# Down products eight groups behind in the mixture of experts, and unread products in the attention's first and last slots

### What is the reference?

```python
def mixture(x, router, gate, up, down, sgate, sup, sdown):   # all tokens flat: 2048 x 128
    probs = softmax(x @ router)                              # 16 experts
    p, i = top_k(probs, 2)                                   # the second layer divides p by its sum
    coeff = sum(one_hot(i, 16) * p[..., None], axis=1)       # 2048 x 16
    out = (silu(x @ sgate) * (x @ sup)) @ sdown              # shared expert, width 128
    for e in range(16):                                      # width 64 in layer 0, 32 in layer 1
        out += (silu(x @ gate[e]) * (x @ up[e]) * coeff[:, e:e + 1]) @ down[e]
    return out

for layer in (0, 1):
    h = layernorm(x) * (1 + ca) + sa
    x = x + ga * mixer[layer](h)                             # Mamba-2, then attention
    h = layernorm(x) * (1 + cb) + sb
    x = x + gb * mixture(h, *weights[layer])
```

### Which lines change?

The change has two parts. In the mixture the down product of step k, and the coefficient product that it reads, now come eight steps behind the gate and up products, with ten buffers for the inner tile in place of three. Only the first unit is transposed ahead of the steps; the transpositions of the other units, the logits (in batches of one, one and two units) and the coefficients are put among the steps. One transfer broadcasts the coefficients of a whole group, where there was one for each expert, and each pair of groups has its own semaphore, where each half of the groups had one. GpSimd normalises 12 of the 16 chunks in place of 8. The unread products at the start of the mixture are 3 of 512 columns in place of 10 of 128. In the attention one unread product of 512 columns stands ahead of the first slot, and one of 256 columns in each of the first seven slots and of the last twelve (65 to 76).

```diff
-    BUFS, WARM = 3, 10
-    HALF = CHUNKS // 2
-    BATCHES = (slice(0, HALF), slice(HALF, CHUNKS))
+    N = UNITS * G
+    LAG, WARM = 8, 3
+    BUFS = LAG + 2
+    BATCHES = ((0,), (1,), (2, 3))
+    TURN_AT, LOGITS_AT = {1: 2, 2: 4, 3: 6}, (1, 6, 11)
+    chunks = lambda k: slice(BATCHES[k][0] * UC, (BATCHES[k][-1] + 1) * UC)
+    ORDER_M = [(kind, x) for k, units in enumerate(BATCHES) for kind, x in (("L", k), *(("C", u) for u in units))]
...
-    s_cb = [[sem(f"cb{p}_{h}") for h in range(2)] for p in range(2)]
+    s_cb = [[sem(f"cb{p}_{h}") for h in range(R // 2)] for p in range(2)]
...
-                for i in range(mo.per):
-                    sp.dma_start(cb[u % 2][i * mo.f:(i + 1) * mo.f, j, :],
-                                 rows[u, mo.per * j + i, :].partition_broadcast(mo.f)
-                                 ).then_inc(s_cb[u % 2][2 * j // R], 16)
+                src = rows[u, mo.per * j:mo.per * (j + 1), None, :].to_broadcast([mo.per, mo.f, UNIT])
+                sp.dma_start(cb[u % 2][:, j, :], src).then_inc(s_cb[u % 2][j // 2], 16)
...
-        for k, own in enumerate(BATCHES):
+        for k, own in enumerate((slice(0, UC), slice(UC, CHUNKS))):
             g.wait_ge(s_var, k + 1)
             nc.gpsimd.tensor_tensor(rstd[:, own], var[:, own], shared.mhalf[:, own], ALU.pow).then_inc(s_rstd, 1)
         g.wait_ge(s_rstd, 2)
-        for c in range(HALF, CHUNKS):
+        for c in range(UC, CHUNKS):
...
+        def logits(k):
+
+            need(pe, pm_r, TURN_M["L", k])
+            for u in BATCHES[k]:
+                pe.wait_ge(xt_r, u + 1)
+                for c in range(UC):
+                    i = (u - BATCHES[k][0]) * UC + c
+                    ins = pe.matmul(PM[:, i * EXPERTS:(i + 1) * EXPERTS], hT[:, u, c * P:(c + 1) * P],
+                                    mo.router[:], start=True, stop=True)
+            ins.then_inc(pm_w, 1)
...
-            pe.matmul(PAcc[k % 2][:, 0:P], shared.ident[:], shared.ident[:], start=True, stop=True)
+            pe.matmul(PAcc[k % 2][:], shared.ident[:], shared.x_tok[:, 0:UC, :], start=True, stop=True)
         turned(0)
-        turned(1)
-        logits(0)
-        logits(1)
-        gate_up(0)
-        gate_up(1)
-        for k in range(UNITS * G):
-            if k == 0:
-                coefficients(0)
-            elif k in (1, 2):
-                turned(k + 1)
-            if k >= 1:
-                down(k - 1)
-                gate_up(k + 1)
-            if k == 1:
-                coefficients(1)
-            elif k in (3, 4):
-                logits(k - 1)
-            elif k in (8, 9):
-                coefficients(k - 6)
+        for k in range(N + LAG):
+            if k < N:
+                gate_up(k)
+            if k >= LAG:
+                down(k - LAG)
+            for u in range(1, UNITS):
+                if k == TURN_AT[u]:
+                    turned(u)
+            for b, units in enumerate(BATCHES):
+                at = k - LOGITS_AT[b]
+                if at == 0:
+                    logits(b)
+                if 0 <= at - 4 < len(units):
+                    coefficients(units[at - 4])
             i = k - (UNITS - 1) * G
-            if i >= 0 and pr is not None:
+            if 0 <= i < G and pr is not None:
                 if i == 0:
                     pe.wait_ge(pm_r, len(TURN_M))
                 pr.start_tensor(pe, PM, i)
-        down(UNITS * G - 1)
...
-        shifted(1)
-        exponentials(0)
-        for k in range(UNITS * G):
+        for k in range(N):
             silu(k)
-            if k < 2:
-                turned_coefficients(k)
-            if k in (1, 2):
-                shifted(k + 1)
-            elif k == 6:
-                exponentials(1)
-            elif k in (8, 9):
-                turned_coefficients(k - 6)
+            for u in range(1, UNITS):
+                if k == TURN_AT[u]:
+                    shifted(u)
+            for b, units in enumerate(BATCHES):
+                at = k - LOGITS_AT[b]
+                if at == 1:
+                    exponentials(b)
+                if 0 <= at - 4 < len(units):
+                    turned_coefficients(units[at - 4])
...
-        def mix(k):
-
-            u, g, b, t = k // G, ORDER[k % G], k % 2, it[k % BUFS]
+        def product(k):
+
+            b, t = k % 2, it[k % BUFS]
             v.wait_ge(up_w, k + 1)
             v.wait_ge(gate_r, k + 1)
             need(v, s_down, k - BUFS + 1)
             V.tensor_tensor(t[:], sg[b][:], PUp[b][:], ALU.mult).then_inc(up_r, 1)
+
+        def mix(k):
+
+            u, g, t = k // G, ORDER[k % G], it[k % BUFS]
             v.wait_ge(up_r, k + 1)
             if g == R:
+                need(v, s_mix, k)
                 v.sem_inc(s_mix, 1)
             else:
-                v.wait_ge(s_cb[u % 2][2 * g // R], 16 * mo.per * R // 2 * (u // 2 + 1))
+                v.wait_ge(s_cb[u % 2][g // 2], 32 * (u // 2 + 1))
                 V.tensor_tensor(t[:], t[:], cb[u % 2][:, g, :], ALU.mult).then_inc(s_mix, 1)
...
-        stats(BATCHES[0])
+        stats(slice(0, UC))
         V.tensor_scalar(shift[:, 0, :], mo.mod[:, 4, :], 1.0, None, ALU.add)
         V.tensor_scalar(shift[:, 1, :], mo.mod[:, 3, :], 0.0, None, ALU.add).then_inc(s_mod, 1)
         v.wait_ge(s_rstd, 1)
-        for c in range(HALF):
+        for c in range(UC):
             ins = V.tensor_scalar(xn[:, c, :], shared.x_tok[:, c, :], bna[:, c, 0:1], rstd[:, c:c + 1],
                                   ALU.subtract, ALU.mult)
-            if c % UC == UC - 1:
-                ins.then_inc(s_xn, 1)
-        stats(BATCHES[1])
+        ins.then_inc(s_xn, 1)
+        stats(slice(UC, CHUNKS))
         v.wait_ge(shared.s_w2, 16 * shared.late)
-        route(0)
-        places(0)
-        weights(0)
-        for k in range(UNITS * G):
-            mix(k)
-            u, i = k // G, k % G
-            if i == 0 and u >= 1:
-                add(u - 1)
-            if k == 4:
-                route(1)
-            elif k == 5:
-                places(1)
-            elif k == 6:
-                weights(1)
-            if u == UNITS - 1 and pr is not None:
+        for k in range(N + LAG):
+            if k < N:
+                product(k)
+            if k >= LAG - 1 and k - LAG + 1 < N:
+                mix(k - LAG + 1)
+            done = k - LAG
+            if done >= G and done % G == 0:
+                add(done // G - 1)
+            for b, units in enumerate(BATCHES):
+                at = k - LOGITS_AT[b]
+                if at == 0:
+                    route(b)
+                elif at == 1:
+                    places(b)
+                elif at == 2:
+                    weights(b)
+            i = k - (UNITS - 1) * G
+            if 0 <= i < G and pr is not None:
                 pr.start_vector(v, PM, i)
         add(UNITS - 1)
 
@@ -2045,8 +2044,18 @@
             else:
                 pr.project(pe, PX, XP[u][slot], slot)
 
+        def warm(bk, cols):
+
+            pe.matmul(bk[:, 0:cols], shared.ident[:], shared.bc[5][:].rearrange("p b d -> p (b d)")[:, 0:cols],
+                      start=True, stop=True)
+
+        warm(PO, 512)
         pe.wait_ge(s_mz, 1)
         for p in range(SLOTS):
+            if p < LEAD + 2:
+                warm(PO, 256)
+            elif 2 * p >= HEADS_ALL + 2:
+                warm(PN[0], 256)
             if (now := out_of(p)) is not None:
                 out_turn(*now)
             if (now := proj_of(p)) is not None:
```

More of the change, by code:

```diff
@@ L1438, in mixture @@
     res = sb(f"{tag}_res", [P, UC, DM])
-    TURN_M = {key: i for i, key in enumerate((("L", 0), ("C", 0), ("C", 1), ("L", 1), ("C", 2), ("C", 3)))}
+    TURN_M = {key: i for i, key in enumerate(ORDER_M)}
     block = ctx.enter_context(nc.Block())
@@ L1494, in turned @@
             ins.then_inc(xt_w, 1)
[L1496 to L1506, removed]
+        def logits(k):
[7 more added lines that the diff above has]
+            ins.then_inc(pm_w, 1)
         def coefficients(u):
-            pe.wait_ge(s_oh, u // 2 + 1)
+            pe.wait_ge(s_oh, next(k for k, units in enumerate(BATCHES) if u in units) + 1)
             need(pe, pm_r, TURN_M["C", u])
@@ L1516, in gate_up @@
         def gate_up(k):
-            if k >= UNITS * G:
-                return
             u, g, b = k // G, ORDER[k % G], k % 2
@@ L1578, in exponentials @@
         def exponentials(k):
-            own = BATCHES[k]
+            own = chunks(k)
             act.wait_ge(s_lg, k + 1)
```

### What does the profiler show before the change?

The page is one execution under the profiler, slowest core; times in us unless marked ns, Lnnn a source line. Parts: engine busy times, 40 slices in busy tenths (PEclk is TensorE's granted clock), DMA queues, the critical chain, the costliest instruction groups (busy, mean ns, idle before and its releaser), DMA issues. The chain is left out here.

```text
span 876.7 us, 15814 instructions
## 1 busy us (share of the span) xinstructions
PE 719.4 (82%) x5477; PEld 451.7 (52%) x5477; DVE 607.1 (69%) x1504; ACT 482.8 (55%) x953; POOL 317.5 (36%) x407
## 2 busy tenths in 40 slices
PE   3277699898988988999745599997889898878887
PEld 3245355555555555555425356654455555545555
DVE  1666888899998989889984355665566666634455
ACT  2166788888888888887631222221455665543321
POOL 2527565555665555555553600024303020004000
PEclk8589999999999999999985799998799999997899
DMA  5301020000010000000000233300000000000222
GB/s 134 147 2 27 7 47 17 6 2 3 17 30 8 2 3 3 2 1 2 3 1 0 90 107 100 96 1 1 0 3 1 1 2 1 1 2 21 79 64 85
DMA packets 33337, 24.56 MB, mean 28 GB/s; under 512 B 17469, under 2 KB 25178, under 8 KB 33258
## 3 DMA queue, kind: packets, MB, share of 16 engines
q1 hardware_dynamic: 30746, 22.75, 9.1%
q10 hardware_dynamic: 2512, 0.79, 0.4%
HBM read 19.73 MB, written 1.31 MB: 24 GB/s over the span
## 5 line engine op out<-in xcount | busy, mean ns | idle before, releaser
L601 PE MATMUL bank<-hnT,wi_all 128*128 128x512 f32 x192 | 119.5, 709 | 20.4 <-DVE cv L1186 9.0
L2128 DVE TENSOR_REDUCE mx<-bank 128x2 f32<-128x512 f32 x128 | 83.8, 687 | 56.7 <-PE bank L1988 56.7
L1186 DVE SCALAR_TENSOR_TENSOR cv<-bank,par,cv 128x510 f32<-128x510 f32 x144 | 107.1, 744 | 15.5 <-ACT cv L908 11.9
L1216 DVE SCALAR_TENSOR_TENSOR eb<-eb,Gs 128x512 f32<-128x512 f32 x128 | 99.1, 796 | 7.3 <-POOL Gs L420 4.5
L2081 ACT ACTIVATE Pt<-bank 128x512 f32<-128x512 f32 x128 | 69.5, 595 | 52.6 <-PE bank L2002 52.5
L1988 PE MATMUL bank<-km,q 32*128 32x256 f32 x512 | 77.6, 420 | 21.0 <-ACT Pt L2081 14.0
L1596 ACT ACTIVATE f_sg<-bank 128x512 f32<-128x512 f32 x56 | 33.5, 598 | 103.1 <-PE bank L1524 99.8
L993 ACT ACTIVATE eb<-bank 128x512 f32<-128x512 f32 x128 | 74.6, 598 | 18.3 <-PE bank L722 17.0
L1533 PEld LDWEIGHTS bank<-moe_down,f_it 128*128 128x128 f32 x448 | 58.9, 198 | 40.5 <-DVE f_it L1688 24.6
L1682 DVE TENSOR_TENSOR f_it<-f_sg,bank 128x512 f32<-128x512 f32 x56 | 38.4, 685 | 59.3 <-PE bank L1524 47.8
L453 POOL TENSOR_TENSOR cv<-cv,prod 128x255 f32<-128x255 f32 (+2 forms) x96 | 73.9, 789 | 8.1 <-ACT cv L908 5.5
(11 more groups left out here) (238 smaller groups left out, 1467.0 us busy)
## 6 DMA issues: line engine op xcount, KB each, us to landing
f_cb<-f_rows SPq DMA_DIRECT2D x64, 128.0 KB, 3.0
f_cb<-f_rows SPq DMA_DIRECT2D x64, 64.0 KB, 2.1
cdiag<-negsel SPq DMA_DIRECT2D x8, 256.0 KB, 2.5
cdiag<-cTs SPq DMA_DIRECT2D x128, 3.0 KB
wi_all<-in_W_in SPq DMA_DIRECT2D x1, 1164.0 KB, 9.9
x_tok<-in_x SPq DMA_DIRECT2D x4, 256.0 KB, 14.6
out_x<-x_tok SPq DMA_DIRECT2D x4, 256.0 KB, 2.4
wo_all<-in_W_out SPq DMA_DIRECT2D x1, 512.0 KB, 7.9
```

The costliest lines, as they stand in the source:

```text
L601: pe.matmul(bk[:], wi_all[:, layer(m), off:off + P], hnT[m % 2][:], start=True, stop=True).then_inc(w, 1)
L1186: ins = V.scalar_tensor_tensor(acc[:, :, s:], src[:, :, :SEQ - s], par[:, layer(m), j:j + 1], acc[:, :, s:], ALU.mult, ALU.add)
L1216: V.scalar_tensor_tensor(e[:], e[:], 1.0, Gs[n % 2][:, i // 2, None, :].to_broadcast([P, 4, CHUNK]), ALU.min, ALU.mult).then_inc(s_M, 1)
L2128: V.tensor_reduce(mx[s][:, :, col], PN[H % NB][:].rearrange("p (c t) -> p c t", c=2), AX.X, ALU.max).then_inc(n_r[H % NB], 1)
```

### How fast was the old version?

| what | us |
|---|---|
| median of 3 runs (877.03 to 878.31) | 877.26 |
| the profiled execution, its own time | 878.47 |
| its span | 876.7 |
| PE busy / DVE busy / ACT busy / POOL busy in the span | 719.4 / 607.1 / 482.8 / 317.5 |

### What was predicted before the run?

The prediction took TensorE to bound the mixture's steady steps and the coefficients its first steps. From 877.3 us it took 13 (mixture 0), 14 (mixture 1) and 3 (attention), about 847; it predicted 848 us, range 839 to 860.

### Faster or slower?

New time over old: 1.0995, so slower.

The changed kernel takes 965.42 us (median of 4 runs, 963.37 to 968.02) against 877.78 us for the kernel before on the same chip: a ratio of 1.0995 with a 95% interval of 1.096 to 1.103. I had forecast 848 us and faster; it is about 88 us slower. The profiled execution took 966.1 us, its span is 964.4 us.

The account below looks back on a forecast made before the run.

Parts of the forecast that it names:

- 3 us of waits left (VectorE's routing, the first broadcast): In mixture 0, the sum's allowance for TensorE's remaining waits, beside 2.5 us for the clock's rise.
- The sum: The whole kernel's forecast: 877.3 us less 13 for mixture 0, 14 for mixture 1 and 3 for the attention, about 847.
- Mixture 0 bound by TensorE, with eight steps ahead to fill the first wait, ending near 590.5 us: Mixture 0: 36 steps of 2.61 us, early gate and up products filling a 6.53 us wait; about 13 us less.
- About 14 us from mixture 1: Mixture 1: 20 steps, 52.2 us, starting near 794.5 us, its last down product ending at 858.7 us instead of 872.6.
- 4 us from the unread products in the attention's first slots, less 1 us in its last: Attention: unread products lift the clock, saving up to 1 us in each of some six slots; last slots delayed.
- The strongest case for a slower kernel, 886 us: Coefficient waits move later, VectorE's routing stalls gate and up products, unread products lengthen 19 slots; chance of slower 0.04.

### Why was the prediction wrong?

The main cause of the measured outcome is one line that the prediction took for free: the merged broadcast of the coefficients. Its source begins with the experts of a group, a dimension of two in mixture 0 and of four in mixture 1, and by the share of the DMA engines that were busy such a transfer ran on about as many of the 16. The DMA share during the broadcasts of mixture 0 was 0.13 and the rate 50 GB/s, where it had been 0.56 and 178 GB/s before. A unit's 2.1 MB then followed the last unit's after about 44.7 us, four units took about 179 us, longer than the whole stage of before (120.6 us); VectorE waited 97.5 us for coefficients and not 18.6, and mixture 0 ended at 681.4 us and not at 603.3. That is 78 of the 88 us; the attention adds 6 and mixture 1 adds 3. Three runs show it. The old transfers put back into the changed kernel: 865.1 us. The merged transfers alone put into the kernel before: 963.8 us, the whole loss without any of the rest; mixture 0 then ended at 685.5 us, so with slow transfers the order of the steps made a difference of 4 us. One merged transfer for each group as in the change, with only the source's two outer dimensions turned, so that the outermost counts 64 or 32 (the coefficients of a group's experts then alternate over the partitions, which are no longer the right values): 853.2 us, with a share of 0.87 and 289 GB/s.

The Trainium skill, page "DMA: Bandwidth & Descriptors", section "Why a DMA increments its semaphore by 16 and not by 1", has the rule: the engines of a transfer are the largest number up to 16 that divides the slowest dimension (other than one) of both sides. The measured shares agree: 0.13 of 16 for two, 0.87 for 64. Rates agree as well, as 512 KB took 10.5 us with two experts to a group and 5.8 us with four.

Point by point:

- **"3 us of waits left (VectorE's routing, the first broadcast)" in mixture 0.** This is the step that failed. The sum had no row for the merged transfer and put its waits at a part of 3 us. TensorE waited 65.0 us for the coefficient products in mixture 0 (8.3 us before), and 81.1 us in both mixtures together (16.9 before). Behind many of these waits the granted clock was lower: the eight matmuls of a down product took 2.07 to 2.08 us behind waits of 8.26, 4.19 and 5.04 us, and 1.05 us in the steady steps. In the stretches of the broadcasts of mixture 0 the mean clock was 0.62 to 0.81, against 1.00 in the steady steps before.
- **Mixture 0 bound by TensorE, with eight steps ahead to fill the first wait, ending near 590.5 us.** Right in its mechanism once the transfers are not slow, and 3 us too good in its size: with the outer dimensions turned the stage ended at 593.1 us and with the old transfers at 593.4, some 10 us sooner than before and not 13. The first wait for a coefficient product fell from 6.53 to 1.2 us. The first gate product came at 479.7 to 480.4 us where 480 had been forecast (at 483.6 us in the run without the attention's unread products, an edit that lies behind this stage). With the dimensions turned TensorE's waits within the stage were 6.3 us and not 3: 3.5 us for coefficient products, 2.2 of them before the last down products, 1.9 us for GpSimd's normalisation of the attention's input and 0.9 us for ScalarE.
- **About 14 us from mixture 1.** From the attention's last product to the last down product it took 86.0 us before, and 71.8 us with the outer dimensions turned, 14.2 us less. That the sum fits so well is in part luck: it had 3.5 us from an earlier first gate product and 10.4 us from the steps, and it was 5.3 and 8.9 us. With the old transfers it took 80.1 us: sixteen issues for each unit, 0.46 us apart, put the last broadcast 9 us later than four did (848.4 against 839.6 us), and the last down products waited for it. So fewer transfers are worth having here; only their form was the fault. In the changed kernel the stage took 89.2 us.
- **4 us from the unread products in the attention's first slots, less 1 us in its last.** With the old transfers, a kernel with these products and one without them can be compared. With them a first slot took 2.0 us in place of 2.95, at a mean clock of 0.89 in the first slots against 0.50, and from its first scores on the attention took 177.3 us against 181.0. But the sum had no term for the unread product of 512 columns, which put the first scores off by 1.8 us: from the end of mixture 0 to the attention's last product it was 182.5 against 184.4 us (183.4 before), so 1.9 us were left of the 3. In the changed kernel, behind the waits, the clock stayed at 0.50 from 684 to 704 us in spite of the unread products, a slot took 3.16 us, and the same stretch took 189.7 us, against 184.4 us with the merged transfers alone in the kernel before, which has no unread products. There the products cost what they were to save. In the kernel's time the gain was not seen: 865.1 us with them, 866.1 us without.
- **The strongest case for a slower kernel, 886 us**, had the wait for the coefficients move to later steps, and the trace shows such waits through all of mixture 0. But it put its time on VectorE's routing and longer slots and not on the transfers; it had the right sign without the cause that the runs show, and was 79 us short.

With the outer dimensions turned the kernel takes 853.2 us, where 848 had been forecast: the rest of the sum was some 5 us too good.

### What carries over to other kernels?

Whoever merges transfers must read which dimension comes first in the new access pattern, and not only count transfers and bytes: here two or four experts in front cost 112 us against 64 or 32 copies in front, at the same size and count. In a profile the sign is a DMA share that stays at a flat small fraction (0.13, two of sixteen) while an engine waits for that transfer. And a term such as "the first broadcast" in a sum needs its own row: a transfer that the change rewrites has no duration in the trace of before.

### What did the runs show of the hardware that was not expected?

A slow transfer also holds up the queue that issues it. In mixture 0 of the changed kernel one issue of the merged broadcast took 0.5 us at first and up to 5.9 us (median 5.1 us); with the dimensions turned, at the same size and count, it took 0.5 to 0.6 us throughout. So the next unit's 32 KB of coefficients, issued at 528.5 us behind it, let its broadcast begin only at 542.7 us; from issue to landing such a transfer took up to 14.3 us, where the longest was 3.6 us before.

The same unread products brought TensorE's clock back within a few microseconds in one kernel and not in the other. With the old transfers the last seven down products of mixture 0 ran for 6.5 us at a granted clock of 1.00, and TensorE then stood idle for 2.7 us. With the first unread products the clock fell, to 0.50 from 597.0 to 599.5 us, and from 600.0 us on it was 1.00 again. In the changed kernel the last down products ran at 0.50 behind a wait of 6.75 us, and TensorE stood idle for the same 2.7 us. Then it was busy for 19.91 of 20 us from 684 to 704 us, the unread products among them, at 0.50, and the upper level came only near 706 us. Without the unread products, behind the same seven down products at 1.00, the first slots ran at 0.50 from 599 to 618 us. Here are the changed kernel's stretch and, below it, the one with the old transfers (columns: us; busy us and count of TensorE, of its weight loads, of VectorE, ScalarE and GpSimd; granted clock, DMA share, GB/s):

```profile
684.00:704.00 20.00, 19.91 (x61) 11.18 (x62) 9.42 (x32) 1.02 (x2) 3.55 (x2) 0.50 0.00 1
```

```profile
596.00:612.00 16.00, 15.00 (x80) 8.50 (x81) 9.73 (x33) 2.31 (x4) 4.01 (x3) 0.89 0.01 2
```

What made the difference between these two no run here shows.
